# One head of sixteen turned by TensorE in the quantised attention, and the low parts of the experts' weights made by VectorE in place of GpSimd

## The diff under test

In the quantised attention head 9 of each tile is no longer turned by a DMA: eight TensorE transposes put it into a PSUM buffer, which it shares with the turned inverses, and VectorE copies it from there into the place that the DMA wrote. The DMA turns the other 120 units. In both mixtures VectorE makes the low part of each weight chunk; GpSimd only waits for some of them, ahead of other work that it keeps.

```diff
...
             self.down_done.wait(act, self.at[p - self.n_slots, B_] + 1)
         self.c.nc.scalar.activation(self.w(p, 0), self.memory.raw[p % 2][:], ACT.Copy).then_inc(self.w_hi.sem, 1)
-    def splits_at(self, act, i):
+    def split_with(self, i):
         p, h = self.steps[i]
         if h == A and p + 2 < self.n_slots:
-            self.split_hi(act, p + 2)
-        elif h == A and self.n_slots <= p + 1 < len(self.order):
-            self.split_hi(act, p + 1)
-
-    def split_lo(self, pool, p):
-        self.w_hi.wait(pool, p + 1)
-        self.c.nc.gpsimd.tensor_tensor(self.w(p, 1), self.memory.raw[p % 2][:], f32(self.w(p, 0)),
+            return [p + 2]
+        if h == A and self.n_slots <= p + 1 < len(self.order):
+            return [p + 1]
+        return []
+    def split_lo(self, dve, p):
+        self.w_hi.wait(dve, p + 1)
+        self.c.nc.vector.tensor_tensor(self.w(p, 1), self.memory.raw[p % 2][:], f32(self.w(p, 0)),
                                        ALU.subtract).then_inc(self.w_lo.sem, 1)
     def gate_up(self, pe, i):
...
         self.silu(act, i)
         for j in self.tails[i]:
             self.take_hi(act, j)
-        self.splits_at(act, i)
+        for p in self.split_with(i):
+            self.split_hi(act, p)
     def on_vector(self, dve, i):
         for j in self.tails[i - 1] if i else ():
             self.take_lo(dve, j)
+        for p in self.split_with(i - 1) if i else ():
+            self.split_lo(dve, p)
         self.multiply(dve, i)
         for j in self.tails[i]:
             self.multiply_routes(dve, j)
...
             @block.gpsimd
             def _(pool):
-                for p in range(L0_CHUNKS):
-                    moe.split_lo(pool, p)
+                for p in range(6, 13):
+                    moe.w_lo.wait(pool, p + 1)
                     if 6 <= p < 10:
                         for t in (2 * (p - 6), 2 * (p - 6) + 1):
                             pool.wait_ge(to.added, NT)
...
                 to.norm_on_vector(dve, 0, A, c.hid, kv.z_first[A], c.rms, None)
                 to.add_tiles(dve, 1, B_, first_banks[B_], c.hid)
                 route.split_gate_lo(dve)
+                moe.split_lo(dve, 0)
                 to.lo(dve, 0, A, moe.acc[A], gain=NC)
+                moe.split_lo(dve, 1)
                 mean_squares(B_)
                 root_on_vector(dve, c, step, r0 + 2, B_, c.rms[:, tiles_of(B_)]).then_inc(to.scaled, 1)
                 to.norm_on_vector(dve, 1, B_, c.hid, kv.z_first[B_], c.rms, None)
...
     nc = c.nc
     LAG_INV, LAG_V = 3, 6
     N = NT * H
+    ON_PE, LAG_T = 9, 2
+    by_dma = [i for i in range(N) if i % H != ON_PE]
     with ExitStack() as ctx:
         n_e, n_p, n_turn = 6, 8, 4
...
         side = c.sb("qa_side", [P, 2], ctx=ctx)
         dummy = c.sb("qa_dummy", [P, 1], ctx=ctx)
         ps_s = [c.ps(f"qa_s{k}", [P, T], ctx=ctx) for k in range(3)]
-        ps_inv = c.ps("qa_ps_inv", [P, NC, P], ctx=ctx)
+        ps_turn = c.ps("qa_ps_turn", [P, HALF], ctx=ctx)
+        ps_inv = ps_turn[:, 0:NC * P].rearrange("p (c q) -> p c q", c=NC)
         ps_o = c.ps("qa_o", [P, NC, P], ctx=ctx)
...
         exp_done = c.sem("qa_exp_done")
         turned = [c.sem(f"qa_turned{k}") for k in range(n_turn)]
+        on_pe, copied = c.sem("qa_on_pe"), c.sem("qa_copied")
         pv_done = c.sem("qa_pv_done")
         inv_done = c.sem("qa_inv_done")
         inv_turned = c.sem("qa_inv_turned")
...
         def taken(engine, i):
-            engine.wait_ge(turned[i % n_turn], i // n_turn * 16 + 16)
+            if i % H == ON_PE:
+                engine.wait_ge(copied, i // H + 1)
+            else:
+                place = by_dma.index(i)
+                engine.wait_ge(turned[place % n_turn], place // n_turn * 16 + 16)
...
             @block.sync
             def _(sp):
-                for i in range(N):
+                for place, i in enumerate(by_dma):
                     sp.wait_ge(exp_done, i + 1)
-                    if i >= n_turn:
-                        taken(sp, i - n_turn)
+                    if place >= n_turn:
+                        taken(sp, by_dma[place - n_turn])
                     sp.dma_start_transpose(pT[i % n_p].rearrange("p (n q) -> p n q", n=NT),
-                                           e[i % n_e][:].bitcast(F16)).then_inc(turned[i % n_turn], 16)
+                                           e[i % n_e][:].bitcast(F16)).then_inc(turned[place % n_turn], 16)
             @block.gpsimd
             def _(pool):
...
                                                start=True, stop=True)
                     ins.then_inc(s_done, 1)
+                def turn(i):
+                    pe.wait_ge(exp_done, i + 1)
+                    if i >= H:
+                        pe.wait_ge(inv_taken, i // H)
+                    for n in range(NT):
+                        ins = nc.tensor.transpose(ps_turn[:].bitcast(BF16)[:, n * P:(n + 1) * P],
+                                                  e[i % n_e][:, n * P:(n + 1) * P].bitcast(BF16), c.ident_bf[:])
+                    ins.then_inc(on_pe, 1)
                 def turn_inv(t):
                     pe.wait_ge(inv_done, t + 1)
+                    pe.wait_ge(copied, t + 1)
                     for ch in range(NC):
                         ins = nc.tensor.transpose(ps_inv[:, ch, :],
                                                   inv[:, 8 * ch:8 * ch + 8, :].rearrange("p h d -> p (h d)"),
...
                         weigh(i - LAG_V)
                     if h == LAG_INV and t > 0:
                         turn_inv(t - 1)
+                    if i < N and h == ON_PE + LAG_T:
+                        turn(i - LAG_T)
             @block.vector
             def _(dve):
...
                     c.steps.on(dve).after(nc.vector.reciprocal(inv_one[:], total[:, t, :]))
                     nc.vector.tensor_copy(inv[:], inv_one[:].unsqueeze(2).to_broadcast([P, H, HD])
                                           ).then_inc(inv_done, 1)
+                def take_turned(i):
+                    dve.wait_ge(on_pe, i // H + 1)
+                    nc.vector.tensor_copy(pT[i % n_p].bitcast(I32), ps_turn[:].bitcast(I32)).then_inc(copied, 1)
                 def finish(t):
                     dve.wait_ge(pv_done, t + 1)
...
                         invert(t - 1)
                     if h == LAG_V and t > 0:
                         finish(t - 1)
+                    if h == ON_PE + LAG_T + 1:
+                        take_turned(i - LAG_T - 1)
                 invert(NT - 1)
                 finish(NT - 1)
...
                         sp.wait_ge(to.added, (4 + h) * TH + t - h * TH + 2)
                         sp.dma_start(out[:, t:t + 2, :], c.x[:, t:t + 2, :]).then_inc(stored, 16)
                 sp.wait_ge(stored, NT // 2 * 16)
-
-            @block.gpsimd
-            def _(pool):
-                for p in range(L1_CHUNKS):
-                    moe.split_lo(pool, p)
             @block.scalar
             def _(act):
...
                     step.after(bn_stats(h * TH + TH - 1))
                 route.clear(dve, step)
+                moe.split_lo(dve, 0)
                 add_projected(A)
                 to.ask_root(dve, step, A)
                 route.split_gate_lo(dve)
...
                 to.norm_on_vector(dve, 4, A, c.x, z[A], c.rstd, c.shift)
                 add_projected(B_)
                 to.lo(dve, 4, A, moe.acc[A])
+                moe.split_lo(dve, 1)
                 to.ask_root(dve, step, B_)
                 to.scale_and_shift(dve, step, 5, r0 + 2, B_)
                 to.norm_on_vector(dve, 5, B_, c.x, z[B_], c.rstd, c.shift)
```

## What the kernel has to compute

```python
def _L1_xattn_ref(x, cond, Wq, bq, Wkv, bkv, Wp, bp):          # 16 heads of 16, 1024 queries, 1024 keys
    q = (x @ Wq + bq).reshape(1, B * N, H, hd)
    kv = (cond @ Wkv + bkv).reshape(1, -1, 2, H, hd)
    k, v = (kv[:, :, 0], kv[:, :, 1])
    ...
    q = _fq_sym(q, axis=-1)
    k = _fq_sym(k, axis=-1)
    v = _fq_sym(v, axis=2)
    attn = jax.nn.softmax(jnp.einsum('bhqd,bhkd->bhqk', q, k), axis=-1)
    attn = _fq_unsigned(attn, axis=-1)
    out = jnp.einsum('bhqk,bhkd->bhqd', attn, v)
    return out.reshape(B, N, C) @ Wp + bp

# a mixture of experts (the other one: top 4 of 16, I = 176, and two shared experts)
def body(acc, params):
    w_gu, w_d, ce = params
    g, u = jnp.split(x @ w_gu.T, 2, axis=-1)
    h = jax.nn.silu(g) * u
    return (acc + h @ w_d.T * ce[:, None], None)
```

## The kernel as it stood

| | before |
|---|---|
| median of three executions | 1195.21 us |
| the profiled execution: its own time, its span | 1194.16 us, 1192.4 us |
| mean granted clock of TensorE | 0.959 |
| busy share of the span: PE, DVE, ACT, POOL | 87%, 65%, 51%, 29% |
| first and last exponential of the quantised attention start at | 761.2 us, 940.5 us |
| transposes, SyncE's queue: 128, least and median time of one at the issuing end | 1231 ns, 1260 ns |
| busy share of VectorE, 560 to 620 us (first mixture) | 39.42 of 60 us |

### Profiler output for the unedited kernel

How to read it: one execution, slowest core, us unless ns; L and a number is a source line. 1 busy time by engine, 2 the same in 40 slices (tenths; PEclk the granted TensorE clock), 3 DMA queues, 4 the chain that set the end, 5 groups by cost and what they waited for, 6 DMA issues and landing times. The chain is left out here.

```text
span 1192.4 us, 17346 instructions
## 1 busy us (share of the span) xinstructions
PE 1041.4 (87%) x5988; PEld 822.3 (69%) x5988; DVE 772.6 (65%) x1322; ACT 607.9 (51%) x1214; POOL 348.7 (29%) x501
## 2 busy tenths in 40 slices
PE   3999549999999998789999997687777688999997
PEld 1777438899899897467777776354444466788886
DVE  3699965656666565655655457788898575544454
ACT  4232036555665554733355444589898654333332
POOL 0122123323443223333222111376675142021200
PEclk9999759999999999989999999799999898999999
DMA  3000010111101000332333310399899724333311
GB/s 125 14 10 1 1 64 2 36 36 35 35 0 35 35 9 1 107 111 71 105 112 93 98 58 1 72 186 179 192 185 184 161 84 126 109 110 111 105 62 56
DMA packets 163107, 92.83 MB, mean 78 GB/s; under 512 B 140000, under 2 KB 141664, under 8 KB 162784
## 3 DMA queue, kind: packets, MB, share of 16 engines
q1 hardware_dynamic: 163040, 91.97, 29.7%
HBM read 57.07 MB, written 1.31 MB: 49 GB/s over the span
## 5 line engine op out<-in xcount | busy, mean ns | idle before, releaser
L2279 DVE TENSOR_REDUCE qa_top<-qa_s 128x1 f32<-128x1024 f32 x128 | 152.3, 1220 | 21.8 <-PE qa_s L2215 21.1
L2304 ACT ACTIVATE qa_e<-qa_s,qa_shift,kv_sq 128x1024 int16<-128x1024 f32 x128 | 153.1, 1202 | 22.6 <-POOL qa_shift L2186 21.5
L1344 POOL TENSOR_TENSOR moe_slot<-moe_raw,moe_slot 128x768 fp32r<-128x768 f32 x41 | 76.3, 1861 | 240.4 <-ACT moe_slot L1333 240.4
L2215 PE MATMUL qa_s<-kv_k_parts,hid 128*128 128x512 bf16 x256 | 78.9, 393 | 27.3 <-ACT qa_e L2304 21.1
L862 PE MATMUL ca_proj<-fT,ca_w 128*128 128x512 f32 x384 | 99.6, 407 | 3.2 <-DVE ca_w L976 3.2
L1374 PE MATMUL rb_moe_acc<-rb_moe_a,moe_slot 128*128 128x512 f32 x300 | 80.3, 405 | 11.6 <-DVE rb_moe_a L1420 11.4
L774 POOL TENSOR_TENSOR ca_e<-ca_e,ca_inv 128x128 f32<-128x128 f32 x64 | 25.7, 401 | 197.0 <-DVE ca_inv L1031 196.9
L862 PEld LDWEIGHTS ca_proj<-fT,ca_w 128*128 128x128 f32 x384 | 70.6, 191 | 18.2 <-DVE ca_w L976 3.6
L1393 DVE TENSOR_TENSOR rb_moe_m<-rb_moe_ps_u,rb_moe_gated 128x512 f32<-128x512 f32 x50 | 34.6, 691 | 72.2 <-PE rb_moe_ps_u L1355 45.1
L1355 PE MATMUL rb_moe_ps_g<-fT,moe_slot 128*128 128x512 f32 x300 | 81.1, 406 | 0.0
L1393 DVE TENSOR_TENSOR tb_moe_m<-tb_moe_ps_u,tb_moe_gated 128x512 f32<-128x512 f32 x48 | 33.2, 692 | 73.8 <-PE tb_moe_ps_u L1355 67.2
(11 more groups left out here) (359 smaller groups left out, 2400.9 us busy)
## 6 DMA issues: line engine op xcount, KB each, us to landing
moe_raw<-in_rb_moe_w SPq DMA_DIRECT2D x25, 384.0 KB, 3.6
moe_raw<-in_tb_moe_w SPq DMA_DIRECT2D x24, 384.0 KB, 3.3
ca_raw<-in_ca_w SPq DMA_DIRECT2D x8, 768.0 KB, 4.3
tb_moe_rows<-tb_moe_routes SPq DMA_DIRECT2D x32, 192.0 KB, 2.8
rb_moe_rows<-rb_moe_routes SPq DMA_DIRECT2D x40, 128.0 KB, 3.0
tb_moe_rows<-tb_moe_routes SPq DMA_DIRECT2D x32, 128.0 KB, 2.9
ca_raw_o<-in_ca_wo SPq DMA_DIRECT2D x8, 256.0 KB, 2.6
tb_moe_rows<-tb_moe_routes SPq DMA_DIRECT2D x32, 64.0 KB, 2.7
```

Source lines behind the costliest of these rows:

```text
L1344: self.c.nc.gpsimd.tensor_tensor(self.w(p, 1), self.memory.raw[p % 2][:], f32(self.w(p, 0)), ALU.subtract).then_inc(self.w_lo.sem, 1)
L2215: ins = nc.tensor.matmul(ps_s[i % 3][:, half * HALF:(half + 1) * HALF], a.q_now[t % 2][:, h, :], a.k_parts[:, h // 2, half * HALF:(half + ...
L2279: nc.vector.tensor_reduce(top[:, i % 4:i % 4 + 1], ps_s[i % 3][:], AX.X, ALU.max, negate=True).then_inc(top_done, 1)
L2304: nc.scalar.activation(e[i % n_e][:], ps_s[i % 3][:], ACT.Exp, bias=shift[:, i % 4:i % 4 + 1], scale=a.sq[:, t, h:h + 1], accum_out=total[ ...
```

## Forecast, written ahead of the run

The prediction took DMA transposes to limit the attention and TensorE the mixtures. Its terms, -6 - 1.5 + 2 + 3 = -2.5 us, gave 1192.7 us, range 1186 to 1201 us.

## On the chip

Faster: a run takes 1.1% less time than it did.

The changed kernel took 1181.23 us (median of 4; 1177.0 to 1184.36 us) beside 1194.92 us of the kernel before on the same chip. The ratio is 0.9889, with a 95% interval from 0.9853 to 0.9926: 13.3 us faster (8.8 to 17.6 us), by 1194.92 times the ratio. The profiled execution took 1180.9 us, its span is 1179.1 us.

The account below looks back on a forecast made before the run.

Parts of the forecast that it names:

- Taking the low parts from GpSimd brings little: In both mixtures, weight subtractions of 1.86 us each leave GpSimd; little gain, since nothing of TensorE waited for them.
- 2 us lost in the first mixture: First mixture: VectorE's added subtractions lengthen TensorE's existing 11.4 us wait for VectorE's low parts, adding 2 us.
- 1.0 us for one subtraction: Mixtures: each weight subtraction moved to VectorE takes about 1.0 us there (0.69 us for 512 columns, times 1.5).
- 3 us lost at the start of the second mixture: VectorE makes the first low part before adding projections; additions start 4.6 us later, first products come 3 us later.
- 6 us saved in the attention and 1.5 us behind it: Quantised attention: 120 DMA-turned units instead of 128 save 6 us, plus 1.5 us at the end from a shorter transpose queue.
- bound 11 us: Quantised attention: most that turning 120 instead of 128 units at 1.41 us could save if DMA transposes are the limit.
- The strongest way to a slower time: Attention held by scores, maximum, shift and exponential; turn and copy save nothing, about 1208 us; slower by over 0.2%: 0.30.
- Its smaller version: Attention partly held by its own loop: half of the saving, giving 1199 us; no chance of its own.

## Afterwards

### Why the prediction was wrong

**The measured cause.** The change made the kernel 13.3 us faster (ratio 0.9889, 0.9853 to 0.9926) where 2.5 us had been forecast. It has two separate gains: about 7 us in and behind the quantised attention (6.5 us in the traces, and 7.3 us for the kernel with only the turn), and about 7 us in the first mixture, less 2 to 3 us at the start of the second. The second gain is what the forecast missed. GpSimd's subtractions of weights read SBUF beside VectorE's routing and held two of its small instructions for 1.2 and 1.5 us each; TensorE waited 3.6 us for the low part queued behind them, and then ran at a granted clock of 0.50, six products in 2.92 us instead of 1.65. With only these two subtractions moved to VectorE, the first mixture took 227.5 us between its first and last gate product instead of 232.8; with all 25 moved and no turn, 227.3 us, and in the changed kernel 226.4 us. With two subtractions of GpSimd on unused data put into the changed kernel, the first held a routing instruction for 0.76 us again, and that place came 0.8 us later; a wait of 3.6 us and the fall of the clock did not come back. For these two the evidence is that they went when the two real subtractions were taken away.

**Taking the low parts from GpSimd brings little: wrong, and this is the step that failed.** The forecast saw that TensorE never waited for GpSimd's subtractions, and concluded that moving them brings little. They were on the path in another way, through VectorE's instructions that they held. The trace before had it: the routing instruction that takes 0.22 us in one place took 1.71 us in another, beside a subtraction of GpSimd.

**2 us lost in the first mixture: wrong in sign.** The forecast let VectorE's new subtractions lengthen the 11.4 us that TensorE already waited for VectorE's low parts. That wait fell to 6.6 us, and the stage became 7.1 us shorter. The forecast's 1.0 us for one subtraction was right (0.96 us measured); only one of them showed in front of a gate product (0.9 us).

**3 us lost at the start of the second mixture: right.** The first low part was put in front of the additions, and waits for the high part. The changed kernel's timeline:

```profile
938.88 0.84 ACT L1333 ACTIVATE tb_moe_slot<-moe_raw 128x768 fp32r<-128x768 f32 x1 [1.60 <-DMA moe_raw<-in_tb_moe_w]
939.82 0.96 DVE L1346 TENSOR_TENSOR tb_moe_slot<-moe_raw,tb_moe_slot 128x768 fp32r<-128x768 f32 x1 [3.18 <-ACT tb_moe_slot L1333]
...
940.70 0.75 DVE L2479 TENSOR_TENSOR x_res<-x_res,tb_moe_ps_g 128x256 f32<-128x256 f32 x2
```

The first addition starts at 940.70 us, 4.9 us behind the first projection (935.81 us), where it started 1.0 us behind it (950.89 and 949.86 us): 3.9 us later, where 4.6 had been worked out. The first gate product comes 15.1 us behind the projection instead of 13.2; in five more traces it was 15.1, 16.4 and 17.0 us with this order, and 12.5 and 13.4 us without. The means of the two kinds, four traces and three, 15.9 and 13.0 us, differ by 2.9 us; between the two profiles of this comparison it is 1.9. Together the mixtures were forecast to cost 5 us; moving the low parts alone saved 4.5 us (ratio 0.9962, 0.9943 to 0.9981). These 9.5 us are most of the 10.8 us between forecast and result.

**6 us saved in the attention and 1.5 us behind it: right in size, not in its reasons, and so partly by luck.** The stretch between first and last exponential shrank by 5.0 us and the end by 1.5 us; the turn alone gave a ratio of 0.9939 (0.9912 to 0.9966), or 7.3 us (4.1 to 10.5). The forecast took the transposes for the limit (bound 11 us) and let the turn and the copy eat half. With head 9 turned neither by the DMA nor by TensorE, and not copied, the stretch took 175.0 us against 174.3 in the changed kernel: turn and copy cost nothing that shows, and the relief alone is worth 4 to 5 us, less than half of the bound. What else paces the stage shows in a timeline of the changed kernel, ScalarE's exponentials with GpSimd's two extra operations of a tile between them:

```profile
831.19 1.20 ACT L2339 ACTIVATE qa_e<-qa_s,qa_shift,kv_sq 128x1024 int16<-128x1024 f32 x1
...
832.39 1.19 ACT L2339 ACTIVATE qa_e<-qa_s,qa_shift,kv_sq 128x1024 int16<-128x1024 f32 x1
...
833.57 1.20 ACT L2339 ACTIVATE qa_e<-qa_s,qa_shift,kv_sq 128x1024 int16<-128x1024 f32 x1
...
834.08 0.73 POOL L2213 TENSOR_TENSOR fT<-qa_prod,fT 128x256 fp32r<-128x256 f32 x1
...
835.20 1.20 ACT L2339 ACTIVATE qa_e<-qa_s,qa_shift,kv_sq 128x1024 int16<-128x1024 f32 x1 [0.34 <-POOL qa_shift L2203]
...
836.44 1.20 ACT L2339 ACTIVATE qa_e<-qa_s,qa_shift,kv_sq 128x1024 int16<-128x1024 f32 x1
...
837.06 0.72 POOL L2216 TENSOR_TENSOR x_res<-x_res,kv_bias_p 128x256 f32<-128x256 f32 x1
...
838.17 1.21 ACT L2339 ACTIVATE qa_e<-qa_s,qa_shift,kv_sq 128x1024 int16<-128x1024 f32 x1 [0.44 <-POOL qa_shift L2203]
```

The exponentials follow one another every 1.18 to 1.24 us, except where GpSimd's 0.73 us stand ahead of a shift; there 1.63 and 1.73 us pass. Where these pauses end, ScalarE was waiting for the shift. Counted over the whole stretch, the 127 steps from one exponential to the next are 26.9 us longer than 1.2 us each before and 21.9 us after. The 15 steps with such an extra operation ahead of the shift hold 6.1 us of this before and 7.0 us after, which the turn does not touch; the other 112 hold 20.8 and 14.9 us. The whole gain lies in these, and what paces the 14.9 us that are left was not tried. TensorE's waits for turned blocks, loads and products added up, fell from 54.5 to 21.8 us, but the stage by only 5.0 us, so most of what fell away had not been on its path. That the turn was free because it falls into such slack was not tried by itself either.

**The strongest way to a slower time, the attention held by its own loop so that turn and copy only cost: did not come.** It needed a turn and a copy that cost 1 us in each tile. Its smaller version, with half of the saving and 1199 us, does not follow from the forecast's own terms: half of 7.5 us saved and 5 us lost in the mixtures give 1196.5 us.

### What to carry to other kernels

Before an engine's work is judged harmless because nobody waits for it, compare the longest and the least duration of the other engines' instructions of the same form: a VectorE instruction of 1.7 us that elsewhere takes 0.2 us, and ends with GpSimd's, is a wait that no table of waits shows. It costs most ahead of an instruction on which TensorE waits, since the wait can be paid again in half clock behind it. Taking work off the busiest resource gives its whole share only as long as nothing else paces the stage: here a sixteenth fewer transposes (11.2 of 179.3 us) shortened the stage by 5.0 us.

### What the runs showed of the hardware

- GpSimd's subtraction of 128 x 768 float32 took 1.86 us and VectorE's 0.96 us.
- Holding goes both ways: VectorE's small instructions with both operands in SBUF ended 0.08 to 0.12 us behind GpSimd's end, and a GpSimd subtraction on unused data that met VectorE's own subtraction took 2.22 us instead of 1.47.
- A wait of TensorE of 3.64 us (3.63 in the kernel with only head 9's turn) was followed by products at a granted clock of 0.50; waits of 0.93 us (with the low parts of only two chunks moved to VectorE) and of 2.19 us (changed kernel) in the same mixture were not followed by such a stretch. The length of one wait does not settle it: behind 2.68 us in the kernel before, six products took 2.52 us, and in the changed kernel without the turn and the copy they took 2.92 us behind a wait of 0.45 us that came after waits of 2.16 and 1.81 us.
- Eight turns of head 9 by TensorE and VectorE per execution could not be told from none (172.5 to 174.3 us against 175.0).
